# Four attention layers on eight cores: head products turned to features by targets, rows spread by DMA, maxima by TensorE, the first two chains interleaved

**Profile.** How to read it: one execution, slowest core, us unless ns; L and a number is a source line. 1 busy time by engine, 2 the same in 40 slices (tenths; PEclk the granted TensorE clock), 3 DMA queues, 4 the chain that set the end, 5 groups by cost and what they waited for, 6 DMA issues and landing times. The chain is left out here.

```text
span 525.4 us, 11558 instructions; the slowest of 8 cores (521.2 to 525.4 us)
## 1 busy us (share of the span) xinstructions
PE 470.5 (90%) x4958; PEld 459.2 (87%) x4958; DVE 404.4 (77%) x782; ACT 270.8 (52%) x330; POOL 69.1 (13%) x63
## 2 busy tenths in 40 slices
PE   0569977999999999999999999999999998874896
PEld 0459976899998999999999999999999998773796
DVE  3077679978998998487796789897696682878894
ACT  1252517376763755477567567666666512352200
POOL 6010641001020000000000010000001401343430
PEclk9969979899999999999999999999999998897799
DMA  5920000000000000000000000000000000000011
GB/s 140 295 77 1 1 1 0 2 2 1 1 1 2 1 1 2 1 1 4 1 1 1 1 3 1 1 1 2 1 2 2 1 1 0 1 2 0 1 41 41
DMA packets 6659, 8.49 MB, mean 16 GB/s; under 512 B 720, under 2 KB 5328, under 8 KB 6608
## 3 DMA queue, kind: packets, MB, share of 16 engines
q1 hardware_dynamic: 5920, 7.35, 4.7%
q10 hardware_dynamic: 688, 0.40, 0.4%
HBM read 6.70 MB, written 1.05 MB: 15 GB/s over the span
## 5 line engine op out<-in xcount | busy, mean ns | idle before, releaser
L1160 PE MATMUL ps<-v,tiles 128*128 128x128 f32 (+1 forms) x2816 | 349.5, 282 | 19.2 <-DVE tiles L530 10.0
L1160 PEld LDWEIGHTS ps<-v,tiles 128*128 128x128 f32 x2816 | 337.5, 197 | 24.2 <-issue 13.5
L530 DVE SCALAR_TENSOR_TENSOR tiles<-r_row,batch_cols,mask_gt 128x1024 f32<-128x1024 f32 x128 | 158.4, 1280 | 13.0 <-PE ps L1160 6.7
L968 ACT ACTIVATE sign<-r_row,batch_cols 128x1024 bf16<-128x1024 f32 x128 | 137.6, 1137 | 0.8 <-DVE weight_part L703 0.8
L300 POOL TENSOR_TENSOR rstd<-var_eps,minus_half 128x8 f32<-128x8 f32 x8 | 17.4, 2172 | 245.4 <-DVE var_eps L451 245.2
L530 DVE SCALAR_TENSOR_TENSOR tiles<-r_row,q,mask_gt 128x1024 f32<-128x1024 f32 x32 | 41.9, 1343 | 3.5 <-ACT r_row L883 3.5
L976 ACT ACTIVATE work_t<-ps 128x1024 f32<-128x1024 f32 x15 | 15.4, 1025 | 47.7 <-PE ps L1263 47.7
L608 DVE SCALAR_TENSOR_TENSOR work<-ps,scale,off 128x128 f32<-128x128 f32 x128 | 34.7, 344 | 4.9 <-PE ps L1160 4.1
L846 ACT ACTIVATE h_t<-ps 128x512 f32<-128x512 f32 x16 | 9.5, 595 | 52.6 <-PE ps L1090 52.4
L983 ACT ACTIVATE z<-ps 128x1024 f32<-128x1024 f32 x15 | 15.4, 1025 | 37.3 <-issue 32.8
L1274 PE MATMUL ps<-w_heads,work_t 128*128 128x128 f32 x256 | 31.4, 276 | 0.3 <-ACT work_t L992 0.3
(11 more groups left out here) (128 smaller groups left out, 383.6 us busy)
## 6 DMA issues: line engine op xcount, KB each, us to landing
tiles<-adj_t_in SPq DMA_DIRECT2D x8, 512.0 KB, 15.2
x_all<-x_in SPq DMA_DIRECT2D x2, 512.0 KB, 9.1
out<-x_all SPq DMA_DIRECT2D x4, 256.0 KB, 2.3
off<-w_out_in SPq DMA_DIRECT2D x1, 512.0 KB, 17.0
w_heads<-w_in_in SPq DMA_DIRECT2D x1, 512.0 KB, 12.2
off<-w_out_in ACTq DMA_DIRECT2D x1, 192.0 KB, 6.2
w_wide<-w_in_in ACTq DMA_DIRECT2D x1, 192.0 KB, 8.3
a_cols<-a_in ACTq DMA_DIRECT2D x1, 11.0 KB, 11.6
```

The source lines that it names most:

```text
L530: nc.vector.scalar_tensor_tensor(tiles[:, k, :], r_row[:, m % 2, :], q_j, mask[:, k, :], ALU.max, ALU.mult).then_inc(tile_ready, 1)
L968: nc.scalar.activation(sign[:, k, :], r_row[:, m % 2, :], ACT.Sign, bias=batch_cols[:, b, MINUS_Q, k, hd:hd + 1]).then_inc(sign_ready, 1)
L1160: last = nc.tensor.matmul(acc(m, it, 0, width), tiles[:, k, it * P:(it + 1) * P], v[:, m % 2, k, 0:width], start=new_bank, stop=(k == T - ...
```

**Old kernel.**

| What | Before |
|---|---|
| median of 3 runs | 527.0 us (526.33 to 528.16) |
| the profiled execution's own time | 527.2 us |
| its span, slowest core | 525.4 us |
| TensorE (PE) busy | 470.5 us, 90% |
| weight loads (PEld) busy | 459.2 us, 87% |
| VectorE (DVE) busy | 404.4 us, 77% |
| ScalarE (ACT) busy | 270.8 us, 52% |
| GpSimd (POOL) busy | 69.1 us, 13% |
| mean granted TensorE clock | 0.961 |
| bytes moved by DMA | 8.49 MB |

**Reference program.**

```python
h = jnp.maximum(_layernorm(x, axis=-1), 0.0)
x = x + _L0_gnn_ref(h, ...)          # masked softmax, one head
# layer 1, for each of 8 heads
hW = jnp.einsum('bnd,hde->hbne', x, W)
e = s1[..., :, None] + s2[..., None, :]
e = jax.nn.softmax(jax.nn.leaky_relu(e, ALPHA), axis=-1)
att = jnp.where(adj > 0, e, jnp.float32(NEG_BIG))
out_h = jax.nn.sigmoid(jnp.einsum('hbnm,hbmd->hbnd', att, hW))
out = jnp.einsum('hbnd,h->bnd', out_h, avg_w[0]) + avg_b[0]
# layers 2 and 3: masked softmax, one head; layer 2 ends in elu
```

**Change tried.** For the heads, `v[:, k]` becomes the stationary operand and the tile the moving one, 512 targets at a time, so the accumulator holds features by targets. The result is scaled by a row instead of a column: DVE transposes the eight reciprocals in 32-blocks, SyncE stores them to DRAM and loads them spread over all partitions. `off` is made in the same layout. The turn of `work` on TensorE and its copy on ACT are gone. The exponentiated source rows of a batch's 8 heads are made on 8 partitions at once, stored, and spread by DMA into three row buffers; the bf16 table and its selection are gone. The partition maxima come from a transpose and a matmul instead of GpSimd. ACT scales the heads' values instead of DVE. The finishing of a head is in two parts, `head_scale` (one map later) and `head_work` (two maps later), and the projection follows at step 6. In the first two maps, the second batch's layer norm, values, exponents and row stand between the steps of the first; the small weights are loaded ahead of the adjacency. For the last head the projection stands at step 2 of the next map. Lines that only move in the order are left out:

```diff
-SIGNS_AT = ((3, T - 1), (3, T - 2))
+SIGNS_AT = ((2, 6), (0, 2))
+WORK_AT, SCALE_AT, PROJECT_AT = 3, 6, 6
+ROWS = 3
...
+            sp.wait_ge(w_loaded, 48)
             for jt in range(T):
                 sp.dma_start(adj_rows[:, jt, :], adj_t_h[jt * P:(jt + 1) * P, :]).then_inc(adj_in[jt], 16)
...
+            def store_row_exps(b):
+                sp.wait_ge(row_exps_ready, b + 1)
+                sp.dma_start(row_exps_d[b], src_rows[:, b, :]).then_inc(row_exps_out, 16)
+                sp.wait_ge(row_exps_out, 16 * (b + 1))
+            def spread_row(m):
+                b, hd = batch_of(m), head_of(m)
+                wait_row_free(sp, m)
+                sp.dma_start(r_row[:, m % ROWS, :], row_exps_d[b, hd:hd + 1].to_broadcast([P, N])).then_inc(row_in[m % ROWS], 16)
+            def spread_scale(m):
+                i = m - FIRST_HEAD
+                sp.wait_ge(scale_ready, i + 1)
+                for quad in range(QUADS):
+                    sp.dma_start(scales_d[i, :, quad * SQ:(quad + 1) * SQ],
+                                 scale_t[quad * SQ:quad * SQ + T, :]).then_inc(scale_out, 16)
+                sp.wait_ge(scale_out, 16 * QUADS * (i + 1))
+                wait_for(sp, acc_read, 2 * (m - 1))
+                row = scales_d[i:i + 1].rearrange("o t p -> o (t p)")
+                sp.dma_start(scale_row[:, i % 2, :], row.to_broadcast([P, N])).then_inc(scale_in[i % 2], 16)
...
-            def reduce_maxes(b):
-                pool.wait_ge(cols_read, b + 1)
-                wait_for(pool, head_args, b)
-                nc.gpsimd.partition_all_reduce(dmaxes[:], col_maxes[:], P, REDUCE_MAX).then_inc(dmaxes_ready, 1)
...
                 dve.wait_ge(head_recip, 2 * i + 2)
...
+                wait_for(dve, scale_out, 16 * QUADS * i)
+                nc.vector.transpose(scale_t[:], scale[:]).then_inc(scale_ready, 1)
+            def head_work(m):
+                i, b = m - FIRST_HEAD, batch_of(m)
+                dve.wait_ge(scale_in[i % 2], 16 * (i // 2 + 1))
...
-                wait_for(dve, work_turned, 2 * i)
-                for it in range(T):
-                    if m in EARLY_TARGETS and it == 0:
+                wait_for(dve, projected, 2 * i)
+                for half in range(2):
+                    if m in EARLY_TARGETS and half == 0:
                         dve.wait_ge(sums_early, early_index(m) + 1)
-                    elif it == EARLY_TARGETS.get(m, 0):
+                    else:
                         dve.wait_ge(tile_used, T * (m + 1))
-                    last = nc.vector.scalar_tensor_tensor(work[:, it, :], acc(m, it, 0, D), scale[:, it:it + 1],
-                                                          off[:, b, it, :], ALU.mult, ALU.add)
-                    if it % TH == TH - 1:
-                        last.then_inc(acc_read, 1)
...
+                    ns = slice(half * HALF, (half + 1) * HALF)
+                    nc.vector.tensor_tensor(work_t[:, ns], acc_t(m, half), scale_row[:, i % 2, ns],
+                                            ALU.mult).then_inc(acc_read, 1)
+                    dve.wait_ge(acc_read, 2 * m + half + 1)
+                    nc.vector.tensor_tensor(work_t[:, ns], work_t[:, ns], off_t[:, b, ns], ALU.add).then_inc(work_ready, 1)
...
+            for k in range(T):
+                tile(0, k)
+                if k == 3:
+                    column_max(1)
+                if k == 4:
+                    exponents(1)
+                if k < T - 2:
+                    make_mask(k + 2)
+            scale_values(1)
+            for k in range(T - 1):
+                tile(1, k)
+                if k == 4:
+                    dve.wait_ge(counted, 1)
+                    nc.vector.tensor_scalar(empty_gt[:], counts_ps, 0.0, None, ALU.is_le).then_inc(empty_ready, 1)
+            finish_masked(0)
+            moments(1, 0)
+            copy_wa_heads()
+            tile(1, T - 1)
+            norm(1, 0)
+            dve.wait_ge(counted, 2)
+            nc.vector.tensor_scalar(empty_ne[:], counts_ne_ps, 0.0, None, ALU.is_le).then_inc(empty_ready, 1)
+            read_cols(0)
+            relu_h(0)
+            head_max(0)
+            head_exponents(0)
...
+                    if m == FIRST_HEAD:
+                        if k == 1:
+                            split_weights(0)
+                        if k == 2:
+                            split_h(0)
+                        if k == 5:
+                            make_base()
+                        if k == T - 1:
+                            finish_masked(FIRST_HEAD - 1)
...
+                    if k == WORK_AT and m > FIRST_HEAD + 1:
+                        head_work(m - 2)
+                    if k == SCALE_AT and m > FIRST_HEAD:
+                        head_scale(m - 1)
...
+            for k in range(T - 1):
                 tile(l2_a, k)
                 if k == 0:
                     weigh(LAST_HEAD - 2)
-            finish(LAST_HEAD)
-            weigh(LAST_HEAD - 1)
-            for k in range(EARLY_SOURCES, T - 1):
-                tile(l2_a, k)
+                if k == 2:
+                    head_work(LAST_HEAD - 1)
+                    head_scale(LAST_HEAD)
+                if k == 3:
+                    weigh(LAST_HEAD - 1)
+                if k == 5:
+                    head_work(LAST_HEAD)
...
+            def row_exps(b):
+                act.wait_ge(src_rows_read, 2 * (b + 1))
+                act.wait_ge(clamp_ready, b + 1)
+                nc.scalar.activation(src_rows[:, b], src_rows[:, b], ACT.Relu, bias=clamp_t[:, b:b + 1],
+                                     scale=-1.0).then_inc(rows_clamped, 1)
+                act.wait_ge(rows_clamped, b + 1)
+                nc.scalar.activation(src_rows[:, b], src_rows[:, b], ACT.Exp, bias=bias_r[0:H],
+                                     scale=-RISE).then_inc(row_exps_ready, 1)
...
+            def scale_head_values(m):
+                par, b, hd = m % 2, batch_of(m), head_of(m)
+                act.wait_ge(exps_ready, b + 1)
+                act.wait_ge(h_ready, 2 * (norm_index(1, b) + 1))
+                wait_for(act, tile_used, T * (m - 1))
+                for jt in range(T):
+                    last = nc.scalar.activation(v[:, par, jt, 0:D], h[:, b, jt, :], ACT.Copy,
+                                                scale=batch_cols[:, b, U, jt, hd:hd + 1])
+                last.then_inc(head_v_ready, 1)
...
                     signs(m, k)
+                if m > FIRST_HEAD + 1:
+                    tanh(m - 2)
+                if m == LAST_HEAD - 1:
+                    exps(LAST_HEAD + 1)
+                for k in range(TH, T):
+                    signs(m, k)
+                if m < LAST_HEAD:
+                    scale_head_values(m + 1)
...
+                if head:
+                    for half in range(targets.start // TH, targets.stop // TH):
+                        last = nc.tensor.matmul(acc_t(m, half), v[:, m % 2, k, 0:D], tiles[:, k, half * HALF:(half + 1) * HALF],
+                                                start=(k == 0), stop=(k == T - 1))
...
+            def turn_maxes(b):
+                pe.wait_ge(cols_read, b + 1)
+                nc.tensor.transpose(maxes_ps, col_maxes[:], ident[:]).then_inc(maxes_turned, 1)
+            def spread_maxes(b):
+                pe.wait_ge(maxes_ready, b + 1)
+                nc.tensor.matmul(dmaxes, maxes[:, 0:1].to_broadcast([H, P]), ident[0:H, 0:H], start=True,
+                                 stop=True).then_inc(dmaxes_ready, 1)
...
             def off_sums(b, half):
                 pe.wait_ge(parts_ready, b + 1)
                 pe.wait_ge(off_made, 1)
-                for it in range(TH * half, TH * half + TH):
-                    for jt in range(T):
-                        for part in range(2):
-                            last = nc.tensor.matmul(aux_b[:, (it % TH) * D:(it % TH + 1) * D],
-                                                    mask_off[:, jt, it * P:(it + 1) * P], h_part[:, part, jt, :],
-                                                    start=(jt == 0 and part == 0), stop=(jt == T - 1 and part == 1))
+                for jt in range(T):
+                    for part in range(2):
+                        last = nc.tensor.matmul(off_ps(b, half), h_part[:, part, jt, :], mask_off[:, jt, half * HALF:(half + 1) * HALF],
+                                                start=(jt == 0 and part == 0), stop=(jt == T - 1 and part == 1))
...
-            def turn_work(m):
-                i = m - FIRST_HEAD
-                wait_for(pe, tanh_ready, 2 * i)
-                for it in range(T):
-                    if it % TH == 0:
-                        pe.wait_ge(acc_read, 2 * m + it // TH + 1)
-                    last = nc.tensor.transpose(aux_a[:, it // TH, (it % TH) * P:(it % TH + 1) * P], work[:, it, :], ident[:])
...
+            for k in range(T):
+                products(0, k)
+                if k == 0:
+                    values(1)
```

(125 more changed lines are left out.)

468 lines of the change are left out of this document (168 added, 300 removed).

**Effect.** Faster: a run takes 2.7% less time than it did.

The kernel after takes 512.9 us (median of 4 runs, 511.57 to 513.75) against 526.9 us: ratio 0.9728, 95% interval 0.9709 to 0.9747, so 14 us faster, half of what was forecast. The profiled execution has spans of 503.1 to 511.8 us on its cores and a mean granted clock of 0.938 to 0.951 (before: 0.961 to 0.964).

The account below looks back on a forecast made before the run. The prediction took TensorE to bound the heads and summed 527 - 26 (heads) - 7 (start) + 4 (end) = 498 us, range 484 to 514, with chances 0.92 faster, 0.02 same, 0.06 slower.

Parts of the forecast that it names:

- The bound: In the heads-only stretch TensorE is the bound, busy 100.00 of 100 us; what leaves it comes off the time.
- The saving of a head: In the heads: a head falls from 19.1 to 17.5 us, 16 x 1.6 = 26 us in all.
- The products: In the heads: 512-wide product records cost 14.4 us a head against 15.4; mostly overlap, so 0.3 us counted.
- The turn and the selection: In the heads: turn of `work` (5.2 us for five heads) and row selection (3.8 us) leave TensorE, about 1.3 us a head.
- the prediction's own rule: In the heads: groups' busy times overlap by some tenth, so removed rows count at nine tenths or less.
- DVE's head: In the heads: DVE loses eight steps and a scaling, gains four wide steps; near 15.3 us a head, below 17.5.
- "perhaps 7 us" from the start: At the start: small loads ahead of the adjacency and interleaved chains cut TensorE's 18.5 and 7.2 us waits, perhaps 7 us.
- The end: At the end: the last projection moves 2 x 1.9 us later and the second batch's chain waits: 4 us lost.
- The rival: Scale's DMA chain lands 3 us too late in every head: 20.5 us a head, about 540 us; slower given 0.06.
- the 10 us that were counted free: In the heads: the scale's way through DRAM has about 10 us, product 6 to next head's product 3, before DVE needs it.

**Why the prediction was right in direction and wrong in size.**

The prediction gave 498 us, 484 to 514, as 26 us from the heads, 7 us from the start and 4 us lost at the end. 512.9 us lies inside the range, but the gain is half of the 29 us forecast, and one term had the wrong sign. On the slowest cores, up to the first head product 5.9 us were lost where 7 should have been won; from there to the fifteenth head's tanh 331.7 us fell to 310.2, 21.5 us in place of 26; the last head and the end lost 2.0 in place of 4.

**The main cause of the measured gain** is the work that left TensorE, which has no idle time in the heads; the main cause of its being half the forecast is the start, below. TensorE no longer turns `work`: with that turn alone taken out of the old kernel the time fell from 527.1 to 513.0 us, 14.1 us, with 0.91 us a head over fourteen heads. The wide products alone, 512 targets at a time, gave 526.6 to 518.3 us, 0.48 us a head. The whole change gains 26.9 / 14 = 1.92 us a head on the five cores whose clock stays up; the remaining 0.53 us are left for the row selection and the other small works, by difference and not by a run of their own.

**The bound, right.** The step was that TensorE bounds the heads, busy for 100 of 100 us, and that removed work comes off the time. It stayed at 100.00 of 100 in the kernel after.

**The saving of a head, right but a little small.** The forecast was 19.1 us falling to 17.5, 1.6 us saved; a head with nothing beside it fell from 19.2 to 17.3 us. The products were put at 0.3 us and gave 0.48; the turn and the selection were put at 1.3 us and gave about 1.4. That 1.3 does not follow from the prediction's own rule: 9.0 us of rows over 4.84 heads, at nine tenths, are 1.7 us. Taking the saving 16 times was sound: with only the making of `mask_off` moved earlier, the way from the first head product to the last tanh fell from 340.2 us before to 310.4, which is 29.8 us or 16 times 1.86. In the kernel after it fell to 320.6, 19.6 us: 7.3 went to a wait in the first head (below) and 2.9 to the lower clock of the slowest core in the heads. DVE's head was put at 15.3 us; the terms given (77.12 us over 4.84 heads, less 2.75 and 1.22, plus 2.6) make 14.6, and the trace has 84.53 us for 43 tiles, 15.7 us a head. It stayed under TensorE's, so this cost nothing.

**The step that failed: "perhaps 7 us" from the start,** from small loads ahead of the adjacency and from interleaving the chains of the two batches. The start lost 5.9 us up to the first head product, 13 us off the forecast. TensorE's wait for the small weights did fall, 18.5 to 10.9 us. The step counted that wait as time saved and did not follow the engines' new orders, each of which puts an early need behind a later one:

- DVE has the second batch's statistics, waiting for `x` until 21.8 us, ahead of the first batch's column maximum; TensorE waits 7.1 us and the first product gains 2.4 us of the 7.6. No run takes this order back, but the cores differ in it: where the second half of `x` came 6.8 us sooner in the same profile, the first head product came at 85.4 us in place of 92.3, against 85.8 on that core in the kernel before.
- GpSimd makes the addend of the second batch's first layer beside DVE's eight norm steps, which take 5.76 us in place of 2.14. With the addend ahead of the inverse root that the norm waits for, they took 2.14 us, 2.3 us came back on the way to the maxima, and the kernel took 508.6 us in place of 512.9. The Trainium skill, VectorE: DVE Perf Modes, section "Two Vector instructions with no wait between them", speaks of a second SBUF read interface, shared with GpSimd, that a one-input instruction uses in a 2-port mode. It names the second input of a two-input instruction as well. The trace agrees with both: the norm steps have one input, and two tile steps, which have two, took 3.25 us beside the first addend where 2.48 is usual. No run separates this from other contention.
- The maxima over the partitions go through TensorE's queue, behind products and row scores: 7.9 us from the column maxima to `tops`, which needs them, against 1.3 with GpSimd's reduction, whose own time is 0.72 us. With GpSimd's reduction back alone the first head product started 9.4 us after the column maxima in place of 13.1 (7.2 before), and the kernel took 505.4 us. The Trainium skill, PSUM — Partial Sum Buffer, section "Engine vs sequencer instructions", says that matmuls start and complete in program order. By that rule a small matmul costs what stands before it; the trace agrees, 0.38 us of work that began 7.4 us after the column maxima.

**A term that was missing: the first head.** The prediction had no wait in it. TensorE takes the first signs, from which it sums the softmax's denominator, one step earlier, and ACT's order has eight scalings, the row exponentials and the 7.0 us making of `mask_off`, the mask of missing edges, in front of them: 7.6 us of waiting on the slowest core, with the clock granted at 0.54 in 100 to 110 us, a mean of its levels 1.2 and 2.4 GHz. On four of the eight cores the clock had already fallen behind the 3.4 us wait for the values `v`; their products ran later and waited 4.8 to 4.9 us for the signs, and the stretch was as long, 49.3 to 49.4 us. With `mask_off` made in ACT's idle time the kernel took 502.8 us, 9.6 us less than the whole change, and the stretch from the first head product to the first head's tanh fell from 49.0 to 41.7 us.

**The end, too dark.** The last head's projection now stands two products later in TensorE's order, which was put at 4 us lost. The last head took 1.9 us longer, and behind it there was no loss, 98.9 against 98.8 us.

**The rival, rightly held small.** A scale row that comes back from DRAM 3 us too late in every head would have made about 540 us (16 times 3 on 498 is 546). For the first head, from the transposed scale (142.1 us) to the issue of its spread (144.5 us) and its landing (3.9 us later, the median) it is 6.3 us, under the 10 us that were counted free, and in no head did DVE wait for it.

With GpSimd's reduction back, the addend first and `mask_off` early, all three in one kernel, it took 498.5 us. That this is the forecast number is in part luck: from the first head product to the last tanh it gained 27.4 us where 26 were forecast for the heads, but its first head product is at 85.8 us, 0.6 us ahead of the kernel before and not 7, and the 4 us of the end were not lost.

**What to carry to other kernels.**

When work is taken from a saturated engine, cost it by undoing it alone, since added busy times of overlapping records can overstate: wide products looked like 1.2 us a head and gave 0.48. When chains are interleaved, read the new order of every engine and ask of each instruction what the critical one behind it now waits for; a start of the first work 7.6 us earlier was lost here at three places before it reached the heads. A tiny step moved to the busiest engine costs its place in the queue, not its duration (0.38 us of work here, 7.4 us after what it needs), and a long copy that was free stops being free when what stands behind it is needed sooner.

**What the runs showed of the hardware.**

Eight fp32 one-input DVE steps of 128 elements took 5.76 us beside GpSimd's two-input work and 2.14 us without it, while GpSimd's steps beside them kept their 1.04 us. Beside DVE's two-input tile steps it was both: GpSimd's first addend step took 1.96 us in place of 1.04, and the tiles 3.25 us in place of 2.48. TensorE's clock fell behind the first head's wait for signs, a gap of 2.6 to 5.7 us, on all 24 cores of the three profiles that had it, during the gap or right behind it. Behind the 2.1 us gap at the second batch's maxima it fell on three of eight cores in the kernel after (0.91 in 160 to 200 us, 1.00 on the five others), at a price of 2.9 us, on none with GpSimd's reduction back or with `mask_off` early, on one with the addend first and on four with all three; so single edits measured against one profile can carry such a step as if it were theirs. Spreads of 512 KB from 4 KB in DRAM, two a head, took 3.9 us (the scale row) and 4.8 us (the source row) from issue to landing, and DVE's tile steps beside them kept their 1.28 us.
